# Order of the bias products between the score maxima, and of one residual sum, on VectorE in an attention and expert kernel

## What was changed

In the slots up to 29, VectorE waits for the query scale and multiplies the first pair's bias right after the first maxima, and only then takes the second pair's maxima and multiplies that bias. The residual sum is put into a function of its own; in slot 29 alone (`n == GROUPS - 3`) it comes behind the scaling of the first pair's probabilities, and in the other slots where it was. No operation is added or removed.

```diff
@@ -898,8 +898,8 @@
                         v_.tensor_reduce(smax[:, 2 * t:2 * t + 2],
                                          ps_s[t][:, :].rearrange("p (h n) -> p h n", h=2),
                                          AX.X, ALU.max, negate=True).then_inc(s_max[t], 1)
-                    dve.wait_ge(s_qscale, g + 1)
-                    for t in range(2):
+                        if t == 0:
+                            dve.wait_ge(s_qscale, g + 1)
                         dve.wait_ge(s_max[t], g + 1)
                         pair = slice(2 * t, 2 * t + 2)
                         v_.tensor_tensor(sbias[:, pair], smax[:, pair], qscale[:, pair],
@@ -923,17 +923,15 @@
                     ln1_moments(g - s + 2 * KV)
                 if n < GROUPS:
                     reciprocals(g, 0)
-                if s == 1 and 1 <= b <= B:
-                    dve.wait_ge(s_xres, (g - s) * 4)
-                    dve.wait_ge(s_wo, g - s)
-                    if b > 1:
-                        dve.wait_ge(s_out, g - s - KV)
-                    v_.tensor_tensor(x2[:, :], ps_o[:, 0:D], x_res[:, :], ALU.add).then_inc(s_x2, KV)
+                if s == 1 and 1 <= b <= B and n != GROUPS - 3:
+                    add_attention(g - s, b)
                 if n < GROUPS:
                     dve.wait_ge(s_rec[0], g + 1)
                     v_.tensor_tensor(probs[:, 0:2, :], probs[:, 0:2, :],
                                      rsums_dve.unsqueeze(2).to_broadcast([P, 2, KEYS]),
                                      ALU.mult).then_inc(s_pn_dve, 1)
+                if n == GROUPS - 3:
+                    add_attention(g - s, b)
                 if s == 1 and 1 <= b <= B:
                     dve.wait_ge(s_x2, g - s)
                     v_.bn_stats(bn6[:, 1, :], x2[:, :]).then_inc(s_bn2, KV)
@@ -998,6 +996,13 @@
+            def add_attention(g4, b):
+                dve.wait_ge(s_xres, g4 * 4)
+                dve.wait_ge(s_wo, g4)
+                if b > 1:
+                    dve.wait_ge(s_out, g4 - KV)
+                v_.tensor_tensor(x2[:, :], ps_o[:, 0:D], x_res[:, :], ALU.add).then_inc(s_x2, KV)
```

## The program it belongs to

```python
x = x + xattn(layernorm(x), ctx, Wq, Wk, Wv, Wo, ...)   # per batch: 128 queries, 256 keys (context and own tokens)
x = x + ffn(layernorm(x), router_w, down_w, up_w)       # 8 experts, top 2, 16 inner columns each

# xattn
q = rope(rms_norm(q_in @ Wq.T));  k = rope(rms_norm(kv_in @ Wk.T));  v = kv_in @ Wv.T
scores = einsum('bhqd,bhkd->bhqk', q, k) * SCALE
probs = softmax(scores, axis=-1)
attn = einsum('bhqk,bhkd->bhqd', probs, v) @ Wo.T
```

## Baseline

| what | before |
|---|---|
| median of 3 runs | 325.67 us (325.27 to 325.71) |
| the profiled execution's own time | 326.51 us |
| span in the profile | 324.8 us |
| TensorE matmul busy | 309.5 us, 95% |
| VectorE busy | 283.3 us, 87% |
| ScalarE busy | 242.0 us, 75% |
| GpSimd busy | 224.9 us, 69% |
| chain that ended last | PE 73%, DVE 11%, ACT 6%, issue 4%, POOL 3%, DMA 3% |
| ScalarE idle before the exponentials, ended by VectorE's bias | 37.0 us of 37.6 |
| VectorE idle before the score maxima | 0.5 us in 60 |

### One profiled run, no edit

How to read it: one execution, slowest core, us unless ns; L and a number is a source line. 1 busy time by engine, 2 the same in 40 slices (tenths; PEclk the granted TensorE clock), 3 DMA queues, 4 the chain that set the end, 5 groups by cost and what they waited for, 6 DMA issues and landing times.

```text
span 324.8 us, 6599 instructions
## 1 busy us (share of the span) xinstructions
PE 309.5 (95%) x1902; PEld 261.7 (81%) x1902; DVE 283.3 (87%) x624; ACT 242.0 (75%) x877; POOL 224.9 (69%) x349
## 2 busy tenths in 40 slices
PE   6997999999999999999999999999999999889884
PEld 4474778888888888889888888889888888778772
DVE  4699998999989998999889988999889978978873
ACT  2698898868887777677787777677788777667731
POOL 5699979888879789488776779478776776334200
PEclk9999999999999999999999999999999999999997
DMA  7902321201000100001000100001000000001000
GB/s 231 337 4 67 99 81 65 68 16 34 1 2 17 49 2 1 0 19 50 0 1 18 49 0 0 0 16 48 0 0 0 33 2 0 1 2 33 2 0 32
DMA packets 7081, 11.23 MB, mean 35 GB/s; under 512 B 912, under 2 KB 5392, under 8 KB 7056
## 3 DMA queue, kind: packets, MB, share of 16 engines
q1 hardware_dynamic: 6480, 9.62, 9.0%
q0 software_dynamic: 288, 1.05, 0.9%
q10 hardware_dynamic: 288, 0.26, 0.2%
HBM read 9.88 MB, written 1.05 MB: 34 GB/s over the span
## 4 chain that ended last, share of the span: by engine, by line
PE 73%; DVE 11%; ACT 6%; issue 4%; POOL 3%; DMA 3%; SPq 0%; DVEq 0%; ACTq 0%; POOLq 0%
PE ps_tr L1157 7%; PE ps_pT L1157 6%; PE ps_o L1152 5%; PE ps_s L1152 4%; PE ps_s L1154 4%; PE ps_s L1153 4%; PE ps_o L1154 4%; PE ps_o L1153 4%; PE ps_q L1152 4%; PE ps_q L1154 4%; PE ps_q L1153 4%; PE ps_kv L1153 3%; PE ps_kv L1154 3%; PE ps_pT L1153 3%; PE ps_pT L1152 3%
## 5 line engine op out<-in xcount | busy, mean ns | idle before, releaser
L676 ACT ACTIVATE probs<-ps_s,sbias,qscale 128x256 f32<-128x256 f32 x124 | 68.7, 562 | 37.6 <-DVE sbias L905 37.0
L767 DVE TENSOR_TENSOR pT_lo<-ps_pT,pT_hi 128x512 fp32r<-128x512 f32 x64 | 43.6, 683 | 6.1 <-ACT pT_hi L549 6.1
L263 POOL TENSOR_TENSOR qrot<-qprod 128x256 f32<-128x256 f32 x30 | 22.1, 738 | 33.9 <-DVE qprod L801 33.6
L549 ACT ACTIVATE pT_hi<-ps_pT 128x512 fp32r<-128x512 f32 x64 | 38.0, 598 | 7.2 <-PE ps_pT L1157 7.2
L1157 PE MATMUL ps_pT<-ident,probs 128*128 128x128 f32 x256 | 38.4, 274 | 2.9 <-DVE probs L934 2.3
L470 POOL TENSOR_TENSOR probs<-probs,rsums_pool 128x512 f32<-128x512 f32 x31 | 32.9, 1060 | 10.7 <-DVE rsums_pool L1109 10.7
L801 DVE TENSOR_TENSOR qprod<-ps_q,q_tab 128x1024 f32<-128x1024 f32 x32 | 39.1, 1221 | 1.3 <-PE ps_q L1154 0.5
L898 DVE TENSOR_REDUCE ps_o<-ps_s 128x2 f32<-128x512 f32 x60 | 38.7, 688 | 0.5 <-PE ps_s L1154 0.5
L1152 PE MATMUL ps_s<-kT_lo,qT_hi 128*128 128x256 f32 x128 | 38.7, 302 | 0.3 <-DVE qT_lo L767 0.2
L1157 PEld LDWEIGHTS ps_pT<-ident,probs 128*128 128x128 f32 x256 | 30.5, 140 | 10.1 <-DVE probs L934 3.0
L1154 PE MATMUL ps_s<-kT_hi,qT_hi 128*128 128x256 f32 x128 | 36.0, 281 | 0.0
(11 more groups left out here) (232 smaller groups left out, 981.0 us busy)
## 6 DMA issues: line engine op xcount, KB each, us to landing
w_raw<-in_weights SPq DMA_DIRECT2D x9, 512.0 KB, 3.6
x_ln<-in_x SPq DMA_DIRECT2D x8, 128.0 KB, 2.3
w_hi<-in_weights POOLq DMA_DIRECT2D x2, 512.0 KB, 6.8
x_res<-in_x SPq DMA_DIRECT2D x8, 128.0 KB, 2.0
out<-later_tokens SPq DMA_DIRECT2D x8, 128.0 KB, 1.9
ctx_raw<-in_ctxT SPq DMA_DIRECT2D x6, 128.0 KB, 2.0
w_raw<-in_weights SPq DMA_DIRECT2D x2, 256.0 KB, 4.9
ffn_in_w<-in_experts_in SPq DMA_DIRECT2D x1, 136.0 KB, 5.8
```

The source lines that it names most:

```text
L549: return a_.activation(dst, src, ACT.Copy)
L676: ins = a_.activation(probs[:, h, :], ps_s[h // 2][:, (h % 2) * KEYS:(h % 2 + 1) * KEYS], ACT.Exp, bias=sbias[:, h:h + 1], scale=qscale[:, ...
L767: return v_.tensor_tensor(dst, src, hi.bitcast(F32), ALU.subtract)
```

## Forecast, written ahead of the run

TensorE was taken to bound the middle, with usable gaps only in the pipeline's filling and from slot 28 on. Terms said to add to -0.3 us were taken to -0.8, giving 324.9 us, 323.7 to 326.3 in 8 of 10 cases.

## Measured

The kernel now needs 0.61% more time.

The kernel became slower: 326.87 us median of 11 runs (326.34 to 329.50) against 325.25 us for the kernel before in the same runs, ratio 1.0061 (95% interval 1.0042 to 1.0081). The profiled execution took 327.17 us, with a span of 325.4 us.

What follows compares the result with a forecast made beforehand.

Steps and rivals of the forecast that it cites:

- The first exponential 0.45 us sooner: In every slot, with the first product between the two maxima, the first exponential was to start about 0.45 us sooner.
- VectorE's price, put at 0.15 us a slot: In each slot VectorE must wait for its own first maximum before the product, estimated at 0.15 us more of VectorE.
- In the middle both effects vanish, because TensorE is busy 40.00 of 40.00 us; -0.5 us: In the TensorE-bound middle, earlier exponentials and VectorE's added time mostly vanish; only seven last slots of batches give -0.5 us.
- The last slot of each batch, where VectorE waited 0.40 us for kT_hi: Seven such slots: kT_hi stands behind ScalarE's exponentials, so a little may come back there, -0.5 us in all.
- The filling of the pipeline, +0.15 us: While the pipeline fills, one slot hangs on the exponentials (-0.3 us) and about three on VectorE alone (+0.45 us).
- Slot 28, -0.15 us through ScalarE: In slot 28, a gain of 0.15 us through ScalarE.
- Slot 29, -0.1 us at most: The 0.42 us sum leaves the path to the first transposes, but aT_lo keeps the output matmuls' start: -0.1 us at most.
- Another 0.5 us faster for slots that were not read: In unread slots ScalarE starts its other work sooner too, so the total was taken from -0.3 to -0.8 us.
- The strongest way to slower, low halves late by 0.15 us in half the slots, 327.0 us: VectorE's low halves reach TensorE 0.15 us late in half of 28 slots: +2.1 us, giving 327.0 us; no own chance given.

## Looking back

### Why the prediction was wrong

The forecast was 324.9 us, 0.8 us faster than the 325.67 us known for the kernel before, with 20 in 100 for slower. The change made the kernel slower, 326.87 us against 325.25 us (ratio 1.0061, 1.0042 to 1.0081). The main cause is the order of the bias products: VectorE must now wait for its own first maxima and gets 0.27 us later in each slot. The scaled probabilities, the low halves, and the product from which GpSimd makes the rotated queries come later, and TensorE waits for them. With that order alone the kernel took 326.45 us against 324.55 us, the whole loss. With that order and the second pair's maxima cut to half the keys, which gives VectorE those 0.27 us back and leaves the exponentials early, it took 323.17 us against 324.55 us. The step that failed is the one that let VectorE's lateness vanish in the middle of the kernel, because TensorE looked fully busy there: slots 8 to 27 were to give 0.5 us back and took 0.78 us more. The price itself was put too low as well, at 0.15 us a slot.

- **The first exponential 0.45 us sooner.** Right, and nearly in size: 0.39 us in slot 20 (ScalarE starts 0.99 us behind the first maxima instead of 1.38). The early start is worth something: with VectorE's time unchanged it made the kernel 1.4 us faster.
- **VectorE's price, put at 0.15 us a slot.** Mis-sized: it was 0.27 to 0.28 us. The first product starts 0.80 us behind the start of the maxima that it reads, where the second maxima used to start after 0.60 us (1.28 us for both, of 0.68 us each). The wait is 0.20 us, and the product itself, which used to stand inside VectorE's wait for the second maxima, adds 0.08 us. In slot 5, where VectorE has no idle time, the slot grew from 8.70 to 8.97 us.
- **In the middle both effects vanish, because TensorE is busy 40.00 of 40.00 us; -0.5 us.** Wrong, and the largest miss: slots 8 to 27 took 0.78 us more (181.75 to 182.53). TensorE was not the only bound there. With half of the second maxima the same slots took 180.49 us, and TensorE's row still says 40.00 of 40.00 us for 200 to 240 us. In slot 20 of the kernel before, TensorE's weight loads stood idle for 0.22 us and its matmul rows show no gap: a matmul's modelled end covers waits of this size. By slots: the first of a batch lost 0.34 us in five, the second 0.44 us, the third 0.09 us, the last gained 0.09 us. In the first slot TensorE used to wait 0.22 us for ScalarE's copy of the experts' gated values behind the exponentials, and that went. A wait of 0.21 us for VectorE's scaled probabilities came, and behind it one of 0.34 us ahead of the transposes of the queries. These start 0.11 us behind the end of GpSimd's rotated queries, which end 4.39 us behind the maxima instead of 4.12, because VectorE's product ahead of them is late; the transposes start at 4.50 us instead of 4.38. In the second slot the scaled probabilities and the low half aT_lo come later. In slot 21 aT_lo starts 4.47 us behind the maxima instead of 4.23, the transposes of the probabilities at 4.27 us instead of 4.14, 0.03 us behind the end of the scaling. The second slots grow by 0.05 to 0.14 us. The Trainium skill's page Perfetto Trace Analysis, section Tensor Engine Instruction, says that the end of a matmul in the profile is an estimate; by that, and by the 180.49 us here, a full PE row is no proof of a bound.
- **The last slot of each batch, where VectorE waited 0.40 us for kT_hi.** The wait shrank to 0.31 us and bought nothing: slot 19 took 9.54 us before and 9.55 us after, and 9.54 us with half of the second maxima. kT_hi started 3.59 us behind the maxima instead of 3.57, and ScalarE now stands idle for 0.30 us ahead of it until TensorE's transposes are there, so earlier exponentials could not bring it sooner.
- **The filling of the pipeline, +0.15 us.** Too small: slots 0 to 7 took 0.62 us more. 0.27 us of it is slot 5. Another 0.30 us is slot 2 (9.72 to 10.02 us), where TensorE waits for weights from memory. This slot was longer still with half of the second maxima (10.21 us), so it does not follow VectorE's time in a slot. In each of these traces the transfer is issued later when GpSimd's low half of the context starts later behind the slot's first maxima: 1.36 us before, 1.72 us after, 1.77 us with half of the second maxima; TensorE's first output matmul starts at 6.05, 6.35 and 6.53 us. That one slot would gain 0.3 us from the exponentials did not show: none of slots 0 to 7 gained more than 0.06 us.
- **Slot 28, -0.15 us through ScalarE.** It took 0.10 us more (8.63 to 8.73). As in the first slots of the other batches, the wait for ScalarE's copy went and the transposes of the queries start later, 4.50 us behind the maxima instead of 4.39, 0.12 us behind the end of the rotated queries.
- **Slot 29, -0.1 us at most.** It was right that aT_lo would stop the gain, but two more waits were missed. The slot took 0.40 us more (8.26 to 8.66), 0.34 us of it by the moved sum. The sum had stood in the 0.2 us that the scaling waits for VectorE's own reciprocal, so taking it away freed 0.23 us and not 0.34 us; and now it stands straight ahead of the moments that read it, which start 0.52 us behind it. aT_lo comes 0.40 us later behind the maxima (4.07 to 4.47 us), and TensorE waits for it. In whole runs the sum moved alone is not to be told from nothing (ratio 1.0005, 0.9989 to 1.0020).
- **Another 0.5 us faster for slots that were not read.** It had no row behind it, and pointed the wrong way. The terms that stand ahead of it (-0.5, +0.15, -0.15 and -0.1 us) also add to -0.6 us, and not to the -0.3 us that the sum was taken on from.
- **The strongest way to slower, low halves late by 0.15 us in half the slots, 327.0 us.** It came to the measured time within 0.2 us, partly by luck: it had the middle lose 2.1 us, which lost 0.78 us, and took off 0.8 us for gains that did not come. What held TensorE was in part other than named: the rotated queries in the first slots of a batch, and the scaled probabilities in the second ones.

Two other causes fell. The moved sum is not the main one: with it moved alone the kernel took 324.65 us against 324.55 us. The earlier exponentials are not what costs: with a spare maximum of 0.2 us between the two products, and the exponentials where they were, the kernel still lost 1.2 us (325.70 against 324.53 us).

What stays open: why GpSimd's low half of the context comes later in slot 2, and how the loss grows between 0.20 and 0.27 us of VectorE in a slot, since one of the two also moves the exponentials. That the first slots wait for the rotated queries is read from the distances; no run moved these queries alone.

### What to carry to other kernels

Before an engine's order is changed so that an operation follows straight on the one that it reads, look for what stood between them: it filled the wait for the result, and an engine without idle time pays that wait in full (here 0.20 us in each slot, on VectorE). Count the new order's cost at each hand-over to the bound engine, those by way of a third engine too (here: probabilities, low halves, the queries that GpSimd rotates), in one slot of each kind, and not by the bound engine's busy share. Starting a consumer earlier is worth having, but only if the producer's other hand-overs don't move.

### What the runs showed of the hardware

- VectorE pays for a wait on its own last result. Start to start, maxima to the next operation take 0.60 us without it and 0.80 us with it (0.79 in slot 29 of the trace with the product order alone); a sum of 128x256 0.34 us and 0.52 us; a reciprocal of 128x2 about 0.08 us and 0.20 us. The Trainium skill, VectorE: DVE Perf Modes, section The DRAIN you can't avoid, reports that eight copies with a semaphore after each took no longer than eight with one behind the last alone. In these traces the maxima signal a semaphore in either order; what costs 0.12 to 0.20 us is that the very next operation waits for it.
- An operation of VectorE from SBUF to SBUF (128x256, float32, one input) took 0.28 us by itself and 0.88 us when GpSimd's product of 1.04 us had started 0.31 us ahead of it; its end lies 0.15 us behind GpSimd's. The longest of 30 took 1.18 us. The Trainium skill, SBUF — State Buffer, section Who interferes with whom, says that the two engines share a pair of ports and that, where VectorE's operation runs in a mode that takes both of its ports, the later one is blocked until the first has finished. No row here shows the mode; the 0.88 us agree with such a block.
